# First chunk of an encoder's second layer: order of weight split, hidden splits and evacuation of the top product

### What does this kernel compute?

```python
def enc(W1, b1, g, be, W2, b2):
    h = jax.nn.gelu(_ln(x @ W1.T + b1, g, be), approximate=False)
    return (h @ W2.T + b2).reshape(Bsz, N, D)
sr = enc(er_W1, er_b1, er_g1, er_be1, er_W2, er_b2)
si = enc(ei_W1, ei_b1, ei_g1, ei_be1, ei_W2, ei_b2)
...
h = jnp.concatenate([z, r_x], axis=1)
h = jnp.maximum(h @ W_top1 + b_top1, 0.0)
```

### What was edited?

ScalarE runs gelus 0 to 3 first, then copies the top product's bank 0 itself (new semaphore `top_first`), then splits unit `u2 + 1`. VectorE splits hidden blocks 0 to 3, evacuates bank 1, splits blocks 4 to 15 and then evacuates banks 2 and 3; `top_evac` now counts three evacuations a pass. The stores of banks 2 and 3 are issued behind the split of unit `u2 + 3`.

```diff
--- before.py
+++ after.py
@@ -207,6 +207,7 @@
         hT_high = sem("hT_high")
         hT_done = sem("hT_done")
         top_evac = sem("top_evac")
+        top_first = sem("top_first")
         s_evac = sem("s_evac")
         st_out = [sem(f"st_out{i}") for i in range(2)]
 
@@ -537,7 +538,7 @@
                     high(half, e, u2, u2)
 
                     def store_top(c):
-                        act.wait_ge(top_evac, it(4) + c + 1)
+                        act.wait_ge(top_evac, it(3) + c)
                         act.dma_start(top_part[e, c, :, bass.ds(half * HB, HB)], stage[c % 2][:, :]).then_inc(st_out[c % 2], 16)
 
                     for k in range(KH):
@@ -547,13 +548,22 @@
                             act.wait_ge(hT_done, it(KH) + k - 1)
                         act.activation(gel[k % 2][:, :], ps[:, 4 + k % 4, :], ACT.Gelu,
                                        scale=col(e * C_ENC + C_G + k), bias=col(e * C_ENC + C_BE + k)).then_inc(gelu_done, 1)
-                        if k == 1:
+                        if k == 3:
+
+                            act.wait_ge(w_used, it(U_PASS) + CREDIT_W + U_ENC1 + U_TOP)
+                            act.wait_ge(st_out[0], it(160) + 16)
+                            act.activation(stage[0][:, :], ps[:, 0, :], ACT.Identity).then_inc(top_first, 1)
                             high(half, e, u2 + 1, u2 + 1)
-                        if k in (2, 4, 6, 8):
-                            store_top(k // 2 - 1)
+                        if k == 4:
+                            act.wait_ge(top_first, it(1) + 1)
+                            act.dma_start(top_part[e, 0, :, bass.ds(half * HB, HB)], stage[0][:, :]).then_inc(st_out[0], 16)
+                        if k == 6:
+                            store_top(1)
                         if k == 11:
                             high(half, e, u2 + 2, u2 + 2)
                     high(half, e, u2 + 3, u2 + 3)
+                    store_top(2)
+                    store_top(3)
 
                     store_s(0, 0, 0)
                     for oc in range(1, 8):
@@ -1007,19 +1017,17 @@
                         dve.tensor_scalar(h[:, bt, :], h[:, bt, :], meanvar[:, bt, 0:1], std[:, 2, bt:bt + 1],
                                           ALU.subtract, ALU.mult).then_inc(ln_done, 1)
 
-                    split_hidden(dve, it, 0)
-                    split_hidden(dve, it, 1)
+                    for k in range(4):
+                        split_hidden(dve, it, k)
 
                     dve.wait_ge(w_used, it(U_PASS) + CREDIT_W + U_ENC1 + U_TOP)
-                    for c in range(4):
+                    for c in range(1, 4):
 
                         dve.wait_ge(st_out[c % 2], it(160) + (c // 2) * 16 + 16)
                         dve.tensor_copy(stage[c % 2][:, :], ps[:, c, :]).then_inc(top_evac, 1)
                         if c == 1:
-                            for k in range(2, 6):
+                            for k in range(4, KH):
                                 split_hidden(dve, it, k)
-                    for k in range(6, KH):
-                        split_hidden(dve, it, k)
 
                     for oc in range(OC):
                         dve.wait_ge(w_used, it(U_PASS) + CREDIT_W + U_ENC1 + U_TOP + 2 * oc + 2)
@@ -1417,8 +1425,10 @@
                                     turn(k + 4)
 
                     for oc in range(8):
-                        if oc < 4:
-                            pe.wait_ge(top_evac, it(4) + oc + 1)
+                        if oc == 0:
+                            pe.wait_ge(top_first, it(1) + 1)
+                        elif oc < 4:
+                            pe.wait_ge(top_evac, it(3) + oc)
                         else:
                             pe.wait_ge(s_evac, it(OC) + oc - 2)
                         second(oc, oc % 4, oc == 0)
```

### What does the profiler show before the change?

How to read it: one execution, slowest core, us unless ns; L and a number is a source line. 1 busy time by engine, 2 the same in 40 slices (tenths; PEclk the granted TensorE clock), 3 DMA queues, 4 the chain that set the end, 5 groups by cost and what they waited for, 6 DMA issues and landing times.

```text
span 3110.2 us, 35646 instructions
## 1 busy us (share of the span) xinstructions
PE 3026.7 (97%) x13096; PEld 2294.0 (74%) x13096; DVE 1250.4 (40%) x1692; ACT 1050.9 (34%) x1304; POOL 1029.9 (33%) x518
## 2 busy tenths in 40 slices
PE   8999999999899999999999999979999999999998
PEld 6878888788787788878878888868888744444443
DVE  3140001400013100141058888863232259999922
ACT  1232111322123211233167887833434222222222
POOL 3434444364343444436421212143333501011010
PEclk9999999999999999999999999989999999999999
DMA  4323333253223333325320101122222411111310
GB/s 171 101 96 117 118 109 105 98 168 123 96 98 105 112 120 109 103 97 166 125 75 28 54 27 34 54 78 85 78 84 79 158 41 48 41 54 41 112 61 0
DMA packets 142149, 277.64 MB, mean 89 GB/s; under 512 B 10721, under 2 KB 82657, under 8 KB 141154
## 3 DMA queue, kind: packets, MB, share of 16 engines
q1 hardware_dynamic: 101042, 246.73, 24.3%
q10 hardware_dynamic: 39984, 29.52, 2.9%
q0 software_dynamic: 1024, 0.07, 0.0%
HBM read 235.38 MB, written 40.90 MB: 89 GB/s over the span
## 4 chain that ended last, share of the span: by engine, by line
PE 71%; issue 17%; POOL 9%; DVE 2%; ACT 0%; POOLq 0%; ACTq 0%; DVEq 0%
PE ps L296 16%; PE ps L297 16%; PE ps L298 16%; PE ps L1574 14%; POOL w_lo L855 8%; PE ps L1623 4%; PE ps L1514 2%; PE ps L1665 1%; PE ps L1638 1%; DVE u_t L1111 1%; POOL x_lo L855 1%; PE ps L1677 0%; DVE hT_hi L969 0%; DVE hT_lo L971 0%; PE ps L1383 0%
## 5 line engine op out<-in xcount | busy, mean ns | idle before, releaser
L855 POOL TENSOR_TENSOR w_lo<-raw,w_hi 128x1024 fp32r<-128x1024 f32 x272 | 653.7, 2403 | 869.2 <-ACT w_hi L492 755.9
L492 ACT ACTIVATE w_hi<-raw 128x1024 fp32r<-128x1024 f32 x224 | 237.5, 1061 | 938.8 <-PE ps L298 938.6
L296 PE MATMUL ps<-w_hi,x_lo 128*128 128x512 f32 x1024 | 400.9, 391 | 25.4 <-POOL w_lo L855 23.2
L296 PE MATMUL ps<-hT_hi,w_lo 128*128 128x512 f32 x1024 | 405.9, 396 | 17.4 <-DVE hT_lo L971 12.7
L297 PE MATMUL ps<-hT_lo,w_hi 128*128 128x512 f32 x1024 | 400.7, 391 | 0.0
L298 PE MATMUL ps<-hT_hi,w_hi 128*128 128x512 f32 x1024 | 400.6, 391 | 0.0
L298 PE MATMUL ps<-w_hi,x_hi 128*128 128x512 f32 x1024 | 400.1, 391 | 0.0
L297 PE MATMUL ps<-w_lo,x_hi 128*128 128x512 f32 x1024 | 400.1, 391 | 0.0
L992 DVE TENSOR_TENSOR h<-ps,b1row 128x512 f32<-128x512 f32 x64 | 39.7, 683 | 640.3 <-PE ps L298 640.3
L1027 DVE TENSOR_SCALAR stage<-ps,colt 128x512 f32<-128x512 f32 x64 | 48.1, 751 | 614.7 <-PE ps L298 614.7
L296 PEld LDWEIGHTS ps<-w_hi,x_lo 128*128 128x128 f32 x1024 | 193.4, 189 | 66.7 <-POOL w_lo L855 23.6
(11 more groups left out here) (163 smaller groups left out, 4892.4 us busy)
## 6 DMA issues: line engine op xcount, KB each, us to landing
raw<-in_w_units SPq DMA_DIRECT2D x272, 512.0 KB, 3.5
raw<-s_T SPq DMA_DIRECT2D x64, 512.0 KB, 4.5
s_T<-stage ACTq DMA_DIRECT2D x64, 256.0 KB, 2.3
at_T<-out_st SPq DMA_DIRECT2D x64, 256.0 KB, 2.3
at_t<-at_T SPq DMA_DIRECT2D x32, 512.0 KB, 3.3
raw<-in_x_units SPq DMA_DIRECT2D x24, 512.0 KB, 3.5
h<-in_x_units ACTq DMA_DIRECT2D x8, 512.0 KB, 10.3
b1row<-in_b ACTq DMA_DIRECT2D x16, 256.0 KB, 3.4
```

The source lines that it names most:

```text
L296: pe.matmul(out, ll, rh, start=start, stop=False)
L492: act.activation(w_hi[u_slot(u, static)][:, :], raw[static % RAW][:, :], ACT.Identity).then_inc(hi_done, 1)
L855: pool.tensor_tensor(lo, raw[slot][:, :].rearrange("p (k b) -> p k b", k=2) if len(lo.shape) == 3 else raw[slot][:, :], hi.bitcast(F32), A ...
```

### How long did it take before?

| | |
|---|---|
| median of 3 runs | 3110.44 us |
| profiled execution, its own time | 3112.94 us |
| its span | 3110.2 us |
| TensorE (PE) busy | 3026.7 us, 97% |
| VectorE (DVE), ScalarE (ACT), GpSimd (POOL) busy | 1250.4, 1050.9, 1029.9 us |
| first two steps of the fourth pass's first chunk start at | 1382.56, 1383.70 us |
| one gelu of 128 x 512 alone (ACT) | 0.78 us |
| two bank evacuations back to back (DVE L1017); median of one | 1.28 us; 0.681 us |
| cast alone, and subtraction, of a hidden block (DVE) | 0.42 us, 0.69 us |
| granted clock, 29 to 32 us around the first chunk, four passes | 1.00, 0.94, 1.00, 0.94 |

### Did it help?

Change in run time: -0.51%.

The changed kernel takes 3095.23 us (median of 6 runs, 3094.37 to 3096.73) where the kernel before, run beside it, takes 3110.96 us: ratio 0.9949, interval [0.9939, 0.9959], or 15.7 us less. The forecast was 10.9 us less. The profiled execution of the kernel after took 3094.37 us with a span of 3092.6 us.

What follows compares the result with a forecast made beforehand. The prediction took TensorE to bound the kernel, stopping only in the second layer's first chunk; stalls give about 2.6 us per pass, 10.4 in four, and clock perhaps about 1 us: 3099.5 us, range 3095.5 to 3104.5.

Steps and rivals of the forecast that it cites:

- Step 2's stall: First chunk of the second layer: about 1.30 us late start vanishes; with step 6, 2.2 us per pass.
- Step 6's stall: Same chunk: about 0.88 us late start vanishes once VectorE's two bank copies (1.28 us) go behind the sixteenth split.
- No new stall at step 4: GpSimd now holds step 4's cast, but its split is ready at 4.3 us, wanted by TensorE at 4.5.
- Step 12 about 0.4 us less late: Stall of about 1.71 us stays, but its weight split starts some 0.4 us earlier against TensorE.
- The start of the chunk: Stays: ScalarE's Identity, estimated at 0.78 us and released 0.1 us sooner, replaces VectorE's 0.68 us copy.
- the clock term: Behind step 12's stall, two passes had matmuls at the 1.2 GHz level; fewer stalls may spare about 1 us.

Runs made afterwards that it cites:

- the other part of the change alone: Changed kernel, but banks 2 and 3 evacuated behind the sixth hidden split as before; early gelus and splits and ScalarE's bank 0 evacuation kept: 3101.52 us, ratio 0.9975.

### Why was the forecast right in its mechanism and too small in its size?

**The main cause.** The change removes two of the three stalls that TensorE had in the first of the second layer's sixteen output chunks, in each of four passes (two encoders times two halves of the batch), and shortens the third. That chunk runs in sixteen steps, each waiting for one block of hidden values that VectorE splits by a cast and a subtraction; undisturbed, a step starts 1.14 us behind the one before it, and steps 2, 6 and 12 came late. TensorE is busy in 97% of the span and sets the end, so this comes straight off it. Where the clock is the same, the first two chunks of a pass last 32.70 us before and 30.05 after: 2.65 us, or 10.6 in four passes, of the 15.7 measured. Most of the rest came with TensorE's clock, which was at 1.2 GHz in place of 2.4 for a shorter time: 3.6 us of the 15.2 by which a second pair of traces differs.

**Step 2's stall, forecast to vanish: right, and its cause shown.** A step came 1.30 us late because GpSimd's weight subtraction held VectorE's cast for 2.05 us in place of 0.42. With only GpSimd's subtraction put off, and ScalarE's order untouched, that cast took 0.43 us and the step came on time. The Trainium skill, "SBUF — State Buffer", section "Who interferes with whom", says that VectorE in a mode with two ports and GpSimd exclude each other for a whole instruction, whoever comes second being blocked. The traces agree: in the fourth pass before, the cast ended at 1385.36 us, 0.28 us behind GpSimd's subtraction (1382.69 + 2.39 us), where a cast left alone takes 0.42 us.

**Step 6's stall, forecast to vanish: right.** It was 0.88 us, from two bank copies between the splits. With these copies alone moved behind the last split, it was gone and a pass took 1.20 us less. With the other part of the change alone it stayed at 0.74 us, and a pass took 1.48 us less.

**No new stall at step 4, whose split was forecast to be ready at 4.3 us and wanted at 4.5: right.** The cast held there takes 1.22 us; in the fourth pass the split was ready 4.2 us behind the chunk's start and the step began at 4.6, on its beat.

**Step 12 about 0.4 us less late, as VectorE keeps its lead at step 6: right in size**, 1.31 us where it was 1.71, with its cast still held for 2.14 us by GpSimd's next weight subtraction. Of the cause 0.26 us is shown: with the copies alone moved the step was 1.45 us late. The rest came only with both parts of the change; with the other part alone it was still 1.72 us late.

**The start of the chunk, forecast unchanged: nearly right.** ScalarE's copy of the bank took 0.60 us, not the 0.78 that a gelu of the same shape takes; from the last matmul of the top product to the chunk's first one it is 1.32 us where it was 1.43 (1369.46 to 1370.78 against 1381.13 to 1382.56). With VectorE doing that copy the kernel took 3096.09 us, and by the traces ScalarE's copy is worth about 0.5 us in all, too little for the medians to resolve, as a later start is mostly taken back at step 12.

**The step that failed: the clock term, mis-sized.** In some passes TensorE's clock fell to 1.2 GHz for some 3.4 us behind the last stall. The forecast said that about 1 us of this might be spared, from matmuls of 0.63 us in place of 0.39 seen in two passes, and its total of 10.9 us holds 10.4 for the stalls and only 0.5 for the clock. The stretch of the first pass that it had looked at ended before the clock fell, which made three passes look like two, and it valued each at less than it costs. Measured, such a low stretch costs 0.8 to 1.0 us, three passes had one in the first trace of before and two in the second, and none has one after in two traces: 2.6 and 1.9 us. And the clock also moved far from the change, for which the forecast had no term. A product near the end that ran at 1.2 GHz in part, for some 10 us before and 7 after, took 15.67 and 15.70 us before and 13.99 us after, twice each: 1.7 us that no row of the first chunk could show. In a second pair of executions the spans differ by 15.2 us: 12.5 in the four pairs of chunks (10.6 from stalls, 1.9 from the clock), 1.7 at that product, 0.1 less by a later first start, and 1.1 in small differences between those places (0.1 each of the way from the first pass to the second and the third to the fourth, 0.4 from the second to the third, 0.5 behind the last); 0.1 in each pass is the earlier start of the chunk. The forecast's 10.9 us was thus the stalls nearly alone.

**What stays open.** Why the low stretch near the end is shorter after isn't settled, though the program there is the same. In eight traces that product took 15.67 to 15.70 us in the four of kernels that keep the old order of the first splits (the kernel before twice, copies moved alone, GpSimd's subtraction put off), and 13.98 to 13.99 us in the four of kernels with splits 0 to 3 first. It goes with that part of the change, then, but no run tried a cause. Nor is it shown why single runs of one kernel fall into groups: with the copies alone moved, five took about 3102 us and five about 3105.5. That the stalls bring on the low stretches behind step 12 rests on counts. None of sixteen passes had one in four traces of the three kernels without the stall of step 6 (the changed kernel twice, copies last alone, and bank 0 evacuated by VectorE); with it there were 3 and 2 of four in the kernel before, 2 of four with early splits and ScalarE's evacuation alone, and 4 of four where GpSimd's subtraction was put off and step 6 came 1.57 us late. The Trainium skill, "TensorE: Matmul & The Clock Gate", section "A second HAM failure mode: psum-queue depth-cycling", tells of a kernel whose clock swings between its two levels as TensorE idles briefly and often between groups of matmuls; the counts agree with that rule in direction.

### What carries over to other kernels?

A cast of float32 on VectorE can be held until a subtraction on GpSimd ends (here 2.05 us in place of 0.42). If the order can't avoid that, let it fall where TensorE has a step or two in hand, and move work without a deadline (here two bank copies) behind the last item that TensorE waits for. Measure a stall from start to start of the waiting matmuls, and value a low stretch of clock in every pass, with windows that reach well past the stall.

### What did the runs show of the hardware that was not expected?

- Idle times of TensorE of 0.64 to 1.48 us were followed by 3.4 us at 1.2 GHz in some passes of the kernel before and not in others (three of four in one trace, two of four in another). The runs of the kernel with GpSimd's subtraction put off split into 3104.35 to 3106.47 us at a mean clock of 0.993 and 3110.33 to 3110.70 us at 0.991.
- The hold seems to work both ways: with GpSimd's subtraction put off and started at 218.79 us, while VectorE subtracted with both operands in SBUF, GpSimd's subtraction took 2.81 us in place of 2.39, and 2.80 or 2.81 us in the other passes. VectorE's two copies from PSUM under that same subtraction took 1.28 us, as without it; only the cast behind them was held.
- Identity from a PSUM bank of 128 x 512 took ScalarE 0.60 us, less than VectorE's copy of the same bank (0.68 us).
